# Context of tile t-2 directly behind the scores of tile t-1, in a linear-attention and FFN layer

### Which function is being tuned?

```python
xn = layernorm(x)                                   # x: (16, 2048, 1024) f32, 16 heads of 64
q, k, v = xn @ Wq, xn @ Wk, xn @ Wv                 # per head; q and k are L2-normalised per head
beta = sigmoid(xn @ Wb + bb)                        # one factor per head and position
s = einsum('blhd,bthd->bhlt', q, k) * beta_t        # no softmax
ctx = einsum('bhlt,bthe->blhe', s * tril, v)        # causal
y = clip((xn @ sign(Wf).T) * scale + bias, -100, 100)
out = x + ctx @ Wo + y
```

### What was edited?

Context and mix move one tile further behind: tile t now runs scores(t-1), then at once context(t-2), and at its end mix(t-2). q is no longer split by the context. The tables of bank turns, ScalarE's copies, VectorE's additions and the stores follow that order. Masked scores get a second buffer (`sT` from 2*D to 4*D columns), x has three buffers instead of four, and the clearing of the state at a new sequence moves to a function of its own, one tile later. Double tiles run mix(a-1), scores(b), context(b-1) behind v. The last tile's tail runs mix(29), scores(31), context(30), y, context(31), mix(30), mix(31).

```diff
--- before.py
+++ after.py
@@ -20,7 +20,7 @@
 CLIP = 100.0
 
 LEAD = 4
-XS = 4
+XS = 3
 XNS = 2
 XTS = 5
 KS = 5
@@ -29,7 +29,7 @@
 CS = 2
 
 
-def attended(t, ntl):
+def scored(t, ntl):
 
     if t < LEAD:
         return []
@@ -90,45 +90,35 @@
         for half in range(2):
             turn(("c", t, half), "ctx_ev", 2 * t + half + 1)
 
+    def attend(t):
+        score(t)
+        if t > 0:
+            context(t - 1)
+
     for t in range(LEAD, ntl):
-        todo = attended(t, ntl)
+        todo = scored(t, ntl)
         turn(("b", t), "z_done", t - LEAD + 2)
+        if t > LEAD:
+            attend(todo[0])
+        pair("k", "kh_done", t)
+        pair("q", "qh_done", t)
         if t == LEAD:
-            pair("k", "kh_done", t)
-            pair("q", "qh_done", t)
             score(0)
-            pair("v", "v_ev", t)
-            context(0)
+        pair("v", "v_ev", t)
+        if len(todo) == 2:
+            pair("w", "w_add", todo[0] - 1)
+            attend(todo[1])
+        if t == ntl - 1:
+            pair("w", "w_add", t - 2)
+            attend(t)
             pair("y", "y_ev", t)
-            pair("w", "w_add", 0)
-        elif len(todo) == 2:
-            score(todo[0])
-            pair("k", "kh_done", t)
-            turn(("q", t, 0), "qh_done", 2 * t + 1)
-            context(todo[0])
-            turn(("q", t, 1), "qh_done", 2 * t + 2)
-            pair("v", "v_ev", t)
-            score(todo[1])
-            pair("w", "w_add", todo[0])
-            context(todo[1])
+            context(t)
+            pair("w", "w_add", t - 1)
+            pair("w", "w_add", t)
+        else:
             pair("y", "y_ev", t)
-            pair("w", "w_add", todo[1])
-        else:
-            score(t - 1)
-            pair("k", "kh_done", t)
-            turn(("q", t, 0), "qh_done", 2 * t + 1)
-            context(t - 1)
-            turn(("q", t, 1), "qh_done", 2 * t + 2)
-            pair("v", "v_ev", t)
-            if t == ntl - 1:
-                pair("w", "w_add", t - 1)
-                score(t)
-                pair("y", "y_ev", t)
-                context(t)
-                pair("w", "w_add", t)
-            else:
-                pair("y", "y_ev", t)
-                pair("w", "w_add", t - 1)
+            if t > LEAD:
+                pair("w", "w_add", todo[-1] - 1)
     return number, bank_of, before
 
 
@@ -171,7 +161,7 @@
     qh = nc.alloc_sbuf_tensor("qh", [128, QS * D], BF16)
     qT = nc.alloc_sbuf_tensor("qT", [128, KS * D], BF16)
     vt = nc.alloc_sbuf_tensor("vt", [128, KS * D], BF16)
-    sT = nc.alloc_sbuf_tensor("sT", [128, 2 * D], BF16)
+    sT = nc.alloc_sbuf_tensor("sT", [128, 4 * D], BF16)
     ctxT = nc.alloc_sbuf_tensor("ctxT", [128, CS * D], BF16)
     Spad = nc.alloc_sbuf_tensor("Spad", [128, 2 * D], BF16)
     outt = nc.alloc_sbuf_tensor("outt", [128, OS * D], F32)
@@ -383,7 +373,7 @@
                     for h01 in range(2):
                         rows = slice(64 * h01, 64 * h01 + 64)
                         v0 = (t % KS) * D + p * 128 + 64 * h01
-                        s0 = half * D + h01 * 512 + i * 128
+                        s0 = (t % 2) * 2 * D + half * D + h01 * 512 + i * 128
                         ins = pe.matmul(into[rows, i * 128:(i + 1) * 128], vt[:, v0:v0 + 64],
                                         sT[:, s0:s0 + 128], start=True, stop=first)
                     if not first:
@@ -403,6 +393,12 @@
                     ins = pe.matmul(pS[rows, 64 * p:64 * p + 64], kh[:, c0:c0 + 64], vt[:, c0:c0 + 64],
                                     start=False, stop=True, skip_group_check=True)
             ins.then_inc(state_full, 1)
+
+        def attend(t):
+
+            scores(t)
+            if t > 0:
+                context(t - 1)
 
         pe.wait_ge(ident_done, 1)
         turn_x(0)
@@ -425,56 +421,34 @@
         for t in range(1, LEAD):
             project("q", Wq, t, 0)
             project("q", Wq, t, 1)
-        t = LEAD
-        beta_logits(t)
-        project("k", Wk, t, 0)
-        project("k", Wk, t, 1)
-        project("q", Wq, t, 0)
-        project("q", Wq, t, 1)
-        scores(0)
-        project("v", Wv, t, 0)
-        project("v", Wv, t, 1)
-        context(0)
-        project("y", Wf, t, 0)
-        project("y", Wf, t, 1)
-        mix(0)
-        for t in range(LEAD + 1, LEAD + 4):
-            a, b = attended(t, NTL)
+        for t in range(LEAD, NTL):
+            todo = scored(t, NTL)
             beta_logits(t)
-            scores(a)
+            if t > LEAD:
+                attend(todo[0])
             project("k", Wk, t, 0)
             project("k", Wk, t, 1)
             project("q", Wq, t, 0)
-            context(a)
             project("q", Wq, t, 1)
+            if t == LEAD:
+                scores(0)
             project("v", Wv, t, 0)
             project("v", Wv, t, 1)
-            scores(b)
-            mix(a)
-            context(b)
-            project("y", Wf, t, 0)
-            project("y", Wf, t, 1)
-            mix(b)
-        for t in range(LEAD + 4, NTL):
-            beta_logits(t)
-            scores(t - 1)
-            project("k", Wk, t, 0)
-            project("k", Wk, t, 1)
-            project("q", Wq, t, 0)
-            context(t - 1)
-            project("q", Wq, t, 1)
-            project("v", Wv, t, 0)
-            project("v", Wv, t, 1)
+            if len(todo) == 2:
+                mix(todo[0] - 1)
+                attend(todo[1])
             if t == LAST:
                 break
             project("y", Wf, t, 0)
             project("y", Wf, t, 1)
-            mix(t - 1)
-        mix(LAST - 1)
-        scores(LAST)
+            if t > LEAD:
+                mix(todo[-1] - 1)
+        mix(LAST - 2)
+        attend(LAST)
         project("y", Wf, LAST, 0)
         project("y", Wf, LAST, 1)
         context(LAST)
+        mix(LAST - 1)
         mix(LAST)
 
     def act_program(act):
@@ act_program: the loops of tile LEAD, of LEAD+1 to LEAD+3 and of the rest become one
+        for t in range(LEAD, NTL):
+            todo = scored(t, NTL)
             beta_of(t, (t % LEAD) * H, (t % LEAD + 1) * H)
+            if t > LEAD:
+                ctx_evac(todo[0] - 1, 0)
+                ctx_evac(todo[0] - 1, 1)
+                spad_evac(todo[0] - 1)
             square(("k", t, 0), n)
             square(("k", t, 1), n + 1)
             rk_of(t)
             square(("q", t, 0), n + 2)
-            ctx_evac(t - 1, 0)
-            ctx_evac(t - 1, 1)
-            spad_evac(t - 1)
             square(("q", t, 1), n + 3)
...
+            if len(todo) == 2:
+                ctx_evac(todo[1] - 1, 0)
+                ctx_evac(todo[1] - 1, 1)
+                spad_evac(todo[1] - 1)
+        for t in (LAST - 1, LAST):
+            ctx_evac(t, 0)
+            ctx_evac(t, 1)
+            if t < LAST:
+                spad_evac(t)
@@ -726,12 +673,20 @@
             for i in range(4):
                 key = ("s", t, i)
                 v.wait_ge(bank_full, fill[key] + 1)
-                if i == 0 and t > 0:
-                    v.wait_ge(bank_full, fill[("c", t - 1, 1)] + 1)
-                v.tensor_tensor(sT[:, i * 512:(i + 1) * 512].rearrange("p (a c) -> p a c", c=TL),
+                if i == 0 and t > 1:
+                    v.wait_ge(bank_full, fill[("c", t - 2, 1)] + 1)
+                s0 = (t % 2) * 2 * D + i * 512
+                v.tensor_tensor(sT[:, s0:s0 + 512].rearrange("p (a c) -> p a c", c=TL),
                                 bank(key).rearrange("p (a c) -> p a c", c=TL),
                                 mask[:, :].unsqueeze(1).broadcast_to([128, 4, TL]),
                                 ALU.mult).then_inc(frees["masked"], 1)
+
+        def new_batch(t):
+
+            if t == 0:
+                return
+            v.wait_ge(bank_full, fill[("c", t - 1, 1)] + 1)
+            v.memset(pS[:, :], 0.0).then_inc(state_zero, 1)
 
         def ffn(t, j):
             key = ("y", t, j)
@@ -810,34 +765,17 @@
             n += 2
             guard(ssq, t, n, guard_q)
             queries(t)
-        t = LEAD
-        logits(t)
-        head_sums(ssk, t, n, 0)
-        head_sums(ssk, t, n + 1, 1)
-        guard(ssk, t, n + 2, guard_k)
-        v.wait_ge(frees["qh_done"], 2 * LEAD)
-        v.memset(pS[:, :], 0.0).then_inc(state_zero, 1)
-        key_factor(t)
-        keys(t)
-        head_sums(ssq, t, n + 2, 0)
-        head_sums(ssq, t, n + 3, 1)
-        n += 4
-        guard(ssq, t, n, guard_q)
-        queries(t)
-        mask_scores(0)
-        stats(t + 2)
-        shift(t + 2)
-        ffn(t, 0)
-        ffn(t, 1)
-        clip(t)
-        mix(0)
-        for t in range(LEAD + 1, LEAD + 4):
-            a, b = attended(t, NTL)
+        for t in range(LEAD, NTL):
+            todo = scored(t, NTL)
             logits(t)
-            mask_scores(a)
+            if t > LEAD:
+                mask_scores(todo[0])
             head_sums(ssk, t, n, 0)
             head_sums(ssk, t, n + 1, 1)
```

(51 more changed lines are left out.)

### What does the profiler show before the change?

How to read it: one execution, slowest core, us unless ns; L and a number is a source line. 1 busy time by engine, 2 the same in 40 slices (tenths; PEclk the granted TensorE clock), 3 DMA queues, 4 the chain that set the end, 5 groups by cost and what they waited for, 6 DMA issues and landing times.

```text
span 665.5 us, 14353 instructions; the slowest of 8 cores (660.0 to 665.5 us)
## 1 busy us (share of the span) xinstructions
PE 636.4 (96%) x4832; PEld 311.6 (47%) x4832; DVE 437.4 (66%) x820; ACT 272.0 (41%) x629; POOL 52.3 (8%) x79
## 2 busy tenths in 40 slices
PE   2969979999999999999999999999999999999997
PEld 1424434555555454555544445554545555454553
DVE  6167777667666766666677666667666666766565
ACT  3303333543444344444443444444444443444440
POOL 6050020001010000000000000000000000000000
PEclk9969998999999999999999999999999999999999
DMA  7999798486575555555655665556545665655534
GB/s 166 209 294 170 114 154 202 89 191 97 128 180 116 128 109 118 130 128 129 118 126 122 104 128 135 130 109 125 130 107 132 128 129 111 131 91 99 111 80 111
DMA packets 117382, 88.26 MB, mean 133 GB/s; under 512 B 99648, under 2 KB 99648, under 8 KB 117312
## 3 DMA queue, kind: packets, MB, share of 16 engines
q1 hardware_dynamic: 106800, 58.22, 37.7%
q0 software_dynamic: 10512, 29.14, 25.1%
HBM read 55.12 MB, written 16.78 MB: 108 GB/s over the span
## 4 chain that ended last, share of the span: by engine, by line
PE 82%; DMA 8%; DVE 4%; ACT 2%; POOL 2%; issue 2%; ACTq 0%; DVEq 0%; SPq 0%; POOLq 0%
PE pB L340 57%; PE pB L352 16%; DMA outt<-wfT 4%; DMA Wk<-wk 3%; PE pB L367 3%; PE pB L387 3%; PE pB L394 2%; PE pS L403 1%; DVE ssq L685 1%; DVE ssk L685 1%; DVE qh L698 1%; PE pB L332 1%; POOL Wv L895 1%; POOL Wk L905 1%; ACT sq L520 1%
## 5 line engine op out<-in xcount | busy, mean ns | idle before, releaser
L352 PE MATMUL pB<-Wo,ctxT 128*128 128x512 bf16 x512 | 115.7, 379 | 1.1 <-ACT ctxT L542 0.9
L340 PE MATMUL pB<-Wq,xnT 128*128 128x512 bf16 x488 | 114.7, 380 | 0.0
L340 PE MATMUL pB<-Wk,xnT 128*128 128x512 bf16 x488 | 110.3, 380 | 0.0
L340 PE MATMUL pB<-Wv,xnT 128*128 128x512 bf16 x472 | 109.0, 385 | 0.0
L340 PE MATMUL pB<-Wf,xnT 128*128 128x512 bf16 x472 | 106.7, 379 | 0.0
L520 ACT ACTIVATE sq<-pB 128x512 f32<-128x512 f32 x126 | 74.6, 597 | 60.1 <-PE pB L340 55.9
L731 DVE TENSOR_TENSOR sT<-pB,mask 128x512 bf16<-128x512 f32 x128 | 79.1, 679 | 0.8 <-PE pB L367 0.4
L352 PEld LDWEIGHTS pB<-Wo,ctxT 128*128 128x128 bf16 x512 | 49.8, 98 | 61.1 <-issue 1.6
L685 DVE TENSOR_REDUCE ssq<-sq 128x8 f32<-128x512 f32 x64 | 43.3, 684 | 46.7 <-ACT sq L520 46.7
L340 PEld LDWEIGHTS pB<-Wv,xnT 128*128 128x128 bf16 x472 | 46.7, 99 | 57.5 <-issue 3.4
L340 PEld LDWEIGHTS pB<-Wf,xnT 128*128 128x128 bf16 x472 | 45.7, 98 | 54.5
(11 more groups left out here) (84 smaller groups left out, 532.7 us busy)
## 6 DMA issues: line engine op xcount, KB each, us to landing
xf<-x SPq DMA_DIRECT2D x32, 512.0 KB, 4.4
outt<-x POOLq DMA_DIRECT2D x31, 512.0 KB, 6.0
out<-outt SPq DMA_DIRECT2D x31, 512.0 KB, 2.8
outt<-wfT POOLq DMA_DIRECT2D x8, 512.0 KB, 26.2
Wv<-wv POOLq DMA_DIRECT2D x8, 256.0 KB, 15.7
Wk<-wk POOLq DMA_DIRECT2D x8, 256.0 KB, 17.6
Wq<-wq POOLq DMA_DIRECT2D x8, 256.0 KB, 26.6
Wo<-wo POOLq DMA_DIRECT2D x8, 256.0 KB, 10.1
```

The source lines that it names most:

```text
L340: ins = pe.matmul(b, slot(xnT, t, XTS, di * 128, di * 128 + 128), W[:, di * D + j * 512:di * D + j * 512 + 512], start=(di == 0), stop=(di ...
L352: ins = pe.matmul(b, slot(ctxT, t, CS, p * 128, p * 128 + 128), Wo[:, p * D + j * 512:p * D + j * 512 + 512], start=(p == 0), stop=(p == P ...
```

### How long did it take before?

| | before |
|---|---|
| time, median of 3 | 666.2 us (665.46 to 667.06) |
| profiled execution, own time / span | 667.18 / 665.5 us |
| spans of the 8 cores | 660.0 to 665.5 us |
| busy TensorE / VectorE / ScalarE / GpSimd | 636.4 (96%) / 437.4 (66%) / 272.0 (41%) / 52.3 us (8%) |
| chain that ended last | TensorE 82%, DMA 8%, VectorE 4%, ScalarE 2% |
| mean granted TensorE clock, per core | 0.987 to 0.995 |

### Did it help?

Run time went up by 0.93%.

The kernel became slower: 672.67 us (672.25 to 672.94) against 666.63 us for the kernel before in the same session. The ratio is 1.0093, with a 95% interval of 1.0075 to 1.011. The profiled execution of after took 672.94 us; its span on the slowest core, core 6, is 671.4 us.

What follows compares the result with a forecast made beforehand. The prediction took TensorE to bound the kernel, with a steady period of 19.49 us. Its terms, -2.2 - 1.6 + 1.1 - 0.9 + 3.6, summed to 0.0 us: forecast 666.3 us, range 663.6 to 669.0.

Steps and rivals of the forecast that it cites:

- Steady tiles: 24 tiles, each with one entry into half-array matmuls less, at about 0.09 us: about 2.2 us faster, no new wait.
- Tail: After TensorE's end: last two stores queue behind a store awaiting a 6.0 us accumulating transfer; about 3.6 us slower.
- Beginning: First tiles: 1.6 us won in double tiles, 1.1 us lost as the first attended tile's next context waits for VectorE.
- The double tiles: Three double tiles: second scores, now behind a mix, no longer wait (0.37 us); with smaller gaps and saved entries, some 1.6 us.
- The end of TensorE's work: Last mix no longer waits 0.87 us for the context copy, covered by the mix before; counted as 0.9 us faster.

### Why was the prediction wrong?

The main cause: the change leaves two waits on transfers in the open that the old order covered (the last stores for the accumulating transfer of tile 30, the first context for x of tile 6), and they cost three to four times the 2.1 us that the steady tiles win. The forecast was 666.3 us, no change; the kernel took 672.67, 6.0 us more than before. With x of tile 30 added by VectorE instead of by an accumulating transfer the kernel took 667.39 us, with x of tile 6 loaded earlier 669.22, with both 664.30.

- Steady tiles, forecast 2.2 us faster by one switch of matmul shape less in a tile: right. Tiles 8 to 30 went from 447.41 to 445.33 us, 0.09 us per tile. The Trainium skill, page "TensorEngine Tiling (Array Packing)", section "Key Properties", says that changing the tiling mode drains TensorE; it names no price, and the trace is in keeping with it and gives one, 0.09 us for the entry behind 512-column matmuls that is saved; behind the scores the context starts as soon as k did (0.55 us both). No run changes the shape alone.
- Tail, forecast 3.6 us slower because the store of tile 30 waits for its accumulating transfer and stands ahead of the last two stores: the mechanism was right, the size was short by 1.0 us. The stretch from TensorE's end to the end of the span went from 3.39 to 7.97 us. The first of the last two stores was issued 3.5 to 4.5 us behind TensorE's end, by core, close to the 4 that were forecast instead of 0.8 (by these two figures the cost is 3.2, not 3.6). But the stores then took longer: each of the two landed in 2.9 to 3.3 us, where it took 2.0 to 2.1 before; now the two and the store of tile 30 go out within 0.9 us, which may be the reason and was not tested by itself. With that x added by VectorE the stretch was 3.56 us.
- Beginning, forecast 0.5 us faster, 1.6 won in the double tiles against 1.1 lost in a wait for VectorE: this step failed. The wait cost 2.7 us instead of 1.1: tiles 4 to 7 and 31 together took 130.7 us in the median of the cores, and 128.0 with x of tile 6 loaded earlier. Tile 5 alone went from 25.19 to 27.52 us in the median, and up to 29.61. The prediction saw that TensorE would reach the first context before VectorE had added the bias, but took VectorE's time in the trace of one core as fixed. It is not: VectorE's program has the statistics of tile 6 ahead of those additions, and that x comes late by an amount that differs by core, 0.5 to 4.1 us of waiting. The slowest core sets the time, so the worst of eight counts. Before the change the first context and the first mix stood behind the same wait and covered it: in the kernel before, loading that x earlier gave only 0.2 us in tiles 4 to 7.
- On top of that wait came the clock, which the prediction left out. On core 7 TensorE stood 2.3 us for the bias additions (2.15 and 0.18), and the 16 matmuls of k behind that took 5.13 us instead of 3.46 at a granted clock that fell to 0.50: 4.0 of the 4.1 us by which that tile, 29.12 us, is longer than the 25.0 it takes without the wait. The Trainium skill, page "TensorE: Matmul & The Clock Gate", section "What's actually happening", says that the chip sets TensorE's clock by how busy it has lately been, at full or half rate; the rows agree, 1.00 and 0.50.
- The double tiles, forecast with the wait at the second scores gone: it is gone, but tiles 6 and 7 together won only 0.35 us (50.73 to 50.38), and tile 5 without its wait 0.2, so 0.5 us and not 1.6.
- Tile 4, which the prediction put at nothing: its scores wait 4.4 us for the scaled k instead of 3.4, since VectorE's merged program sums half of the squares of q first. With both waits above taken away the tile still took some 0.9 us more than before, the context and mix that left it set aside; no run shows the price of that order alone.
- The end of TensorE's work, forecast 0.9 us faster since the last mix no longer waits for the context copy: the copy's wait is gone, but the last scores now wait 1.38 us for the transposed q instead of 0.59. With q no longer split by the context, its scaling comes later behind its end: the transpose is issued 5.0 us after q's matmuls end, 4.2 before. The two cancel.

The medians over the cores add up to 5.6 us (4.6 + 3.1 - 2.1) of the 6.0 measured. The tail is the larger loss, and nearly the same on every core (7.7 to 8.6 us); the beginning differs by core, and as the time is that of the slowest core, it may well account for the last 0.4 us.

### What carries over to other kernels?

Before moving work later by a stage, look at what that work hides at both ends: the last stage now has its whole chain (addition, transfer, store, and whatever is queued behind that store) after the engine's end, and the first stage lacks the work that covered a late load. A wait that reads 4 us on an engine off the critical path is harmless only as long as the busy engine has something to do meanwhile; look for the order that would put it on the path, and on all cores, not only on that of the page. Both losses went away without giving up the change: with an addition moved from a transfer to VectorE, which had time for it, and a load issued before three transposes: that kernel took 664.30 us, 0.4% less than the kernel before.

### What did the runs show of the hardware?

Waits of 2.3 us on TensorE in tile 5 cost 4.1 us on core 7: the granted clock was 0.50 from 110 to 112 us, and 0.80 in the next 2. On core 5 waits of 1.5 us (1.35 and 0.18) cost 1.6 (26.63 against 25.0), and the granted clock stayed at 1.00. So a wait can cost more than its length, where the clock falls behind it.

The accumulating transfer of tile 30, 512 KB, took 5.8 to 6.7 us by core from the last addition to the issue of the store that waits for it. On core 6 such transfers land 7.2 us after their issue in the median, where a plain store of that size takes 2.6. At the end of this kernel taking that one transfer out shortened the tail by 4.4 us.
